# Delta stage: where the second run's reads are masked and where the last four columns of its solve are computed

## The edit

The masking of the second run's reads goes ahead of the second solve. The second solve is cut: eleven columns stay ahead of the steps, and the last four are computed one in each of the first four steps, at the end of VectorE's work for the step.

```diff
+LATE_COLUMNS = 4
...
-                def solve(run):
+                def solve(run, first=0, last_column=CK - 1):
                     t = inverse[run]
                     each = EACH[run]
-                    dve.wait_ge(a_in[run], 16 * GH)
-                    for j in range(CK - 1):
+                    if first == 0:
+                        dve.wait_ge(a_in[run], 16 * GH)
+                    for j in range(first, last_column):
...
                 solve(0)
                 for c in range(3):
                     key(c)
-                solve(1)
                 mask_reads(1)
+                solve(1, 0, CK - 1 - LATE_COLUMNS)
                 for z in range(2):
                     carries(0, z)
                 for c in range(NC):
...
                     if c + 3 < NC:
                         key(c + 3)
+                    if c < LATE_COLUMNS:
+                        solve(1, CK - 1 - LATE_COLUMNS + c, CK - LATE_COLUMNS + c)
```

## The computation

```python
A = jnp.tril(jnp.einsum('bhncd,bhnmd->bhncm', kbc, kc), -1)
T = jax.scipy.linalg.solve_triangular(I + A, jnp.broadcast_to(I, A.shape), lower=True)
u = T @ vc
w = T @ kbc

def step(S, inp):
    q_i, k_i, u_i, w_i = inp
    u_t = u_i - w_i @ S
    attn_i = jnp.tril(jnp.einsum('bhcd,bhmd->bhcm', q_i, k_i))
    o_i = q_i @ S + attn_i @ u_t
    S = S + jnp.einsum('bhcd,bhce->bhde', k_i, u_t)
    return (S, o_i)
```

## Baseline

| | us |
|---|---|
| median of 3 runs | 2226.29 |
| lowest and highest | 2223.6 to 2230.7 |
| the profiled execution's own time | 2225.47 |
| its span in the trace | 2223.7 |
| VectorE busy in the span | 1277.5 (57%) |
| TensorE matmuls busy in the span | 1772.2 (80%) |

### One profiled run, no edit

One profiled execution on the slowest core, in us unless ns is written; L12 is line 12 of the kernel. 1 busy time (PEld: TensorE's weight loads), 2 busy tenths in 40 slices (PEclk: granted clock), 3 DMA queues, 4 the chain that ended last, 5 costly groups with the idle time before them and its releaser, 6 DMA issues. The chain is left out here.

```text
span 2223.7 us, 49221 instructions
## 1 busy us (share of the span) xinstructions
PE 1772.2 (80%) x19300; PEld 1381.5 (62%) x19301; DVE 1277.5 (57%) x2844; ACT 922.1 (41%) x1928; POOL 443.5 (20%) x428
## 2 busy tenths in 40 slices
PE   8999975657699777999985499956885569965895
PEld 8999941312488644444444399954665569954894
DVE  6564549779555656877837222234877465546232
ACT  6565546457000043777762133324452324411342
POOL 0000007629100100000004322230001445503121
PEclk9999987969899977999995699987886555575898
DMA  4110000000000023212208111132120320006113
GB/s 164 49 27 19 10 14 0 1 0 0 1 1 1 9 68 95 37 37 48 43 1 297 53 52 50 51 97 43 18 35 2 88 55 0 1 31 246 44 50 95
DMA packets 115093, 107.46 MB, mean 48 GB/s; under 512 B 53091, under 2 KB 104352, under 8 KB 114338
## 3 DMA queue, kind: packets, MB, share of 16 engines
q1 hardware_dynamic: 107970, 92.18, 15.1%
q0 software_dynamic: 6720, 13.80, 1.8%
q10 hardware_dynamic: 288, 0.00, 0.0%
HBM read 78.78 MB, written 34.67 MB: 51 GB/s over the span
## 5 line engine op out<-in xcount | busy, mean ns | idle before, releaser
L374 PE MATMUL img_out<-img_w,img_feat 128*128 128x192 f32 x1728 | 283.7, 328 | 12.5 <-ACT img_feat L352 9.2
L374 PEld LDWEIGHTS img_out<-img_w,img_feat 128*128 128x128 f32 x1728 | 283.1, 192 | 12.4 <-ACT img_feat L352 8.8
L1368 DVE TENSOR_REDUCE att_peak<-att_bank 128x1 f32<-128x512 f32 x240 | 153.1, 684 | 39.5 <-PE att_bank L1475 38.0
L1422 ACT ACTIVATE att_probs<-att_bank 128x512 f32<-128x512 f32 x240 | 132.0, 611 | 70.8 <-PE att_bank L1487 70.6
L297 DVE SCALAR_TENSOR_TENSOR img_rest<-img_x,img_back,img_whole 128x1024 f32<-128x1024 f32 x60 | 77.0, 1284 | 118.6 <-ACT img_whole L339 118.6
L1475 PE MATMUL att_bank<-values_k,values_q 96*128 96x512 bf16 x480 | 123.8, 324 | 8.3 <-DVEq L1361 6.4
L666 PE MATMUL txt_bank<-txt_read,all_ident 128*128 128x512 f32 x192 | 98.0, 627 | 28.5 <-POOL txt_read L463 28.5
L1487 PE MATMUL att_bank<-values_q,values_k 99*128 99x512 bf16 x480 | 113.9, 303 | 1.9 <-ACT att_probs L1422 1.0
L463 POOL TENSOR_TENSOR txt_read<-txt_state,txt_c_row 128x1536 f32<-128x1536 f32 x32 | 110.0, 3439 | 4.8 <-DVE txt_state L545 4.8
L545 DVE TENSOR_TENSOR_SCAN txt_state<-txt_decay,txt_bank 128x1536 f32<-128x1536 f32 x32 | 107.3, 3353 | 6.0 <-ACT txt_bank L616 4.9
L2040 PE MATMUL moe_slots_bank<-moe_w,moe_slots_hT 128*128 x576 | 101.8, 327 | 0.7 <-DVE moe_slots_y L1976 0.7
(11 more groups left out here) (466 smaller groups left out, 4134.4 us busy)
## 6 DMA issues: line engine op xcount, KB each, us to landing
moe_w<-in_moe_w SPq DMA_DIRECT2D x16, 576.0 KB
ffn_w<-in_ffn_w SPq DMA_DIRECT2D x16, 576.0 KB
qk_rows<-qk_parts SPq DMA_DIRECT2D x8, 720.0 KB, 6.0
values_q<-qk_rows SPq DMA_DIRECT2D x72, 80.0 KB, 2.7
values_k<-qk_rows SPq DMA_DIRECT2D x72, 80.0 KB, 3.0
img_x<-in_x SPq DMA_DIRECT2D x20, 256.0 KB, 2.9
moe_x_rows<-in_moe_blank SPq DMA_DIRECT2D x1, 4632.0 KB, 17.0
moe_slots_x<-moe_x_rows SPq DMA_DIRECT2D x48, 96.5 KB, 1.9
```

Source lines behind the costliest of these rows:

```text
L374: ins = nc.tensor.matmul(out[:, t, 0:C], feat[:, g % RING, part, t * P:(t + 1) * P], w[:, k, :], start=(k == 0), stop=(k == KTILES - 1))
L1368: ring.take(nc.vector.tensor_reduce(peak[:, j, s, 0:1], bank[:, slot, :], AX.X, ALU.max))
L1422: ring.take(nc.scalar.activation(probs[:, m % KEEP, j, 0:UNIT], bank[:, slot, :], ACT.Exp, scale=float(D) ** -0.5))
```

## On the chip

The edit hardly moved the run time (-0.23%).

| | before | after |
|---|---|---|
| median of 20 runs, us | 2228.63 | 2223.75 |
| lowest and highest, us | 2222.04 to 2237.09 | 2216.04 to 2229.85 |
| ratio after to before, 95% interval | | 0.9977 (0.9966 to 0.9987) |
| span of the profiled execution, us | 2223.7 | 2223.8 |
| from the end of the first solve to the first matmul of step 0, us | 26.12 | 20.57 |

The kernel became faster by 4.9 us as the medians have it, and by 0.13 to 0.34% as the ratio has it. The two profiled executions have the same span all the same, and so a span cannot show this change. In the trace of the kernel after, the first solve ended 8.09 us later (1779.83 against 1771.74 us), behind code that is the same in both. So I read both traces from the end of the first solve on.

A forecast was written before the change was run, and what follows sets the result against it. The prediction took VectorE's program order to bound the kernel around the change. A start 5.0 us sooner, less 1.0 us for columns in the steps, gave -4.0 us: 2222.3 us, range 2218.0 to 2226.5.

The forecast's parts named there:

- VectorE's program order bounds the start of the steps: Ahead of the first step, TensorE stands 5.30 us until VectorE ends the second solve, masks the reads and makes first carries.
- The masking, mostly in the idle time ahead of the solve, leaving 1.3 us of delay: Ahead of the second solve, the 2.89 us masking fills VectorE's 1.62 us idle time; about 1.3 us remains as delay.
- A start 5.0 us sooner: At step 0, TensorE's own work becomes the limit; the first step starts near 1792.9 instead of 1797.86 us.
- A cost of 1.0 us for the columns in the steps: In the first four steps, columns stick out of VectorE's 1.0 us gaps, delaying next states by 0.3 to 1.4 us.
- Later solutions that cost nothing: The second run's solutions come some 13 us later but are wanted only at chunk 20, so cost nothing.
- The sum: Over the whole kernel, -5.0 us at the start plus 1.0 us in the steps gives -4.0 us, 0.18% of the time.

## Looking back

### Why the prediction was right, and where its terms were off

The cause of the gain is that the first of the 40 steps starts 5.55 us sooner: 20.57 instead of 26.12 us behind the end of the first solve. Before, TensorE had its products ready and stood 5.30 us while VectorE ended the second solve and masked the reads; after, the masking fills a wait for data, four columns are done later, and TensorE starts the step right behind its own preparations. These cannot begin before the first run's solutions are back from DRAM, 15.3 us behind the first solve. The whole stage became 5.6 us shorter in the trace (170.86 against 176.50), and the kernel 4.9 us by the medians of 20 runs. The forecast was 2222.3 us, a gain of 4.0, by the same mechanism; 2223.75 were measured. That the two lie only 1.45 us apart is in part luck: the forecast counted from 2226.29 us, the median of three runs, where twenty runs have 2228.63, and its gain was 0.9 us too small; the two errors pull against each other.

- **That VectorE's program order bounds the start of the steps** was right. With eight columns late instead of four VectorE idled 6.26 us ahead of the carries, and the stage ended at the same time: the limit has passed to TensorE, to GpSimd, which prepares TensorE's blocks, and to the solutions' way back from DRAM, which GpSimd waits for.
- **The masking, mostly in the idle time ahead of the solve, leaving 1.3 us of delay**, was right: the second solve began 4.76 instead of 3.68 us behind the end of the first one, a delay of 1.1 us. But the prediction took this move as VectorE's time alone. With the masking moved alone the stage gained 1.6 us, with the columns moved alone 3.1, with both 5.5. (Two idle times that the trace puts down to TensorE's own issue are taken off in these three numbers; they differ from run to run, 1.7 us in all before, 1.6 after, 0.4 with the masking alone and 1.05 with the columns alone. The start of step 0, which holds none of them, came 1.76, 3.18 and 5.55 us sooner.) The sum of the two parts is 4.8, and both together give more, because a masking that is left behind the shortened solve runs beside GpSimd: two operations of GpSimd, which TensorE waits for, then took 1.89 and 1.69 us instead of 0.61 and 0.82.
- **A start 5.0 us sooner** was 0.55 too small: TensorE's first matmul of the step followed its last products with no gap, where the prediction had left some 0.3 us, and those products were ready 0.1 us sooner than before, counted from the first solve.
- **A cost of 1.0 us for the columns in the steps** was the term that was mis-sized. In each step VectorE waits some 1.0 us for TensorE between the transposing of a key and the next state. The columns do stick out of this gap, by 0.55, 0.42, 0.31 and 0.08 us, 1.4 in all (the prediction had between 0.3 and 1.4), and the next state does come later. The step that failed is the next one, that such a delay reaches the steps. VectorE has two more waits for TensorE in each step, 0.22 and 0.41 us, and TensorE sets the pace, busy for 145 of the 150 us. With the four columns left out the stage was only 0.2 us shorter, and not at all once TensorE's two issue idles are taken off.
- **Later solutions that cost nothing** was right: they were done 15.6 us later counted from the first solve (the prediction had 13), and in the trace of the kernel after GpSimd waits for solutions to come back only once, for those of the first run.
- **The sum** of -4.0 us stands against -5.6 in the stage and -4.9 over the whole kernel, where the interval of the ratio is 2.9 to 7.6 us (0.13 to 0.34% of 2228.63). The two profiled executions had the same span, 2223.7 and 2223.8 us, because the equal code ahead of the delta stage took 8.1 us longer in one of them, and the stages behind it 2.4 us less.

### What to carry to other kernels

When one engine's work is taken out from ahead of a loop, the gain ends where the next engine's own preparations end: read that end in the trace first, and move no more than reaches it. Here part of it is a way through DRAM, 15.3 of 20.6 us, which the moves of VectorE's work behind it left as it was (15.2 to 15.4 us with every one of them). In a loop that another engine paces, work fits into the sum of all waits of a step, not only into the gap where it is put: here 1.6 us fitted into 1.64, and 1.96 us did not. And before an operation is moved, or left where something else moves away, look at what GpSimd does in its new place: here the same masking ran undisturbed ahead of the solve, and beside GpSimd it took 2.4 us of the step's early start away.

### What the runs showed of the hardware

- GpSimd's block of solutions (`delta_t_block`) took 0.61 us alone and 1.89 beside VectorE's masking, its folding of a key (`delta_read_key`) 0.45 alone, 0.82 beside the solve and 1.69 beside the masking; the masking itself took 3.31 instead of 2.85 us for its two operations.
- TensorE stood 0.42 to 1.19 us in its first pass through the step, and 0 to 0.81 us in the last step, released by no semaphore that the trace shows; kernels that are equal in TensorE's order had different values. In all eleven cases one packet of the instruction queue (DMA queue q8, 0.02 MB) had run 2.2 to 3.0 us before TensorE went on, as at 1801.65 and 1946.95 us in the kernel after, where it went on at 1804.32 and 1949.63. With the masking alone the last step has such a packet too and no idle time. That TensorE stood for its instructions fits this, but no run tried it.
- Equal code ahead of the stage ended between 1771.74 and 1779.83 us in the six traces (one of the kernel before, one of the kernel after, four of its variants), and the tail behind it took 273.0 to 278.2 us. These spreads of 8.1 and 5.2 us are as large as what the change moved (5.6 us).
